# First expert stage: routing of all eight batches moved out of the attention loop into the stage's own head; loads of rows and weights alternate

## The diff under test

Attention no longer normalizes, routes and scatters. It only takes the moments of batches 0 to 6 and, in the last batch, all their deviations at once, into `first_mv` and `first_rstd`, which the experts stage reads. That stage then normalizes, routes and scatters all eight batches, one batch a group, each normalized ahead of the one being placed. In both experts stages the weights of slot 0 alone are loaded before the wait for the scatters, where those of three slots were; after it rows and weights alternate. The finish of an attention half moves from unit 20 to 19.

```diff
 # attention, VectorE
-                        if n == R_MOMENTS - sooner:
-                            r_moments(b - 1)
-                        if n == R_SCALE - sooner:
-                            r_deviation(b - 1)
-                            r_normalize(b - 1, 0, TT // 2)
-                        if n == R_SCALE2 - sooner:
-                            r_normalize(b - 1, TT // 2, TT)
-                        if n == R_CHOOSE - sooner:
-                            r_choose(b - 1)
-                        if n == R_PLACE - sooner:
-                            r_place(b - 1)
+                    elif n == R_MOMENTS:
+                        r_moments(b - 1)
+                        if last:
+                            r_variance()
+                    if last and n == R_SCALE + 1:
+                        r_deviation()
 # attention, GpSimd
-                    if n in R_SCATTER and b >= 2:
-                        r_scatter(b - 2, R_SCATTER.index(n))
-                    if n == R_SCALE2 + 1 and not first:
-                        r_index(b - 1)
 # attention, TensorE
-                        if n == R_TURN - sooner:
-                            r_turn(b - 1, last)
-                        if n == R_LOGITS - sooner:
-                            r_logits(b - 1)
-                        if n == R_RANK - sooner:
-                            r_ranks(b - 1)
...
-        FIN = (20, 2)
+        FIN = (19, 2)
 # experts, SyncE
-            for q in range(SLOTS - 1):
-                weights(0, q, f > 0)
-            sp.wait_ge(s["scat_done"], 16 * TT * (B // 2 + 1) + 16 * NT * f)
-            sp.wait_ge(s["scat_odd"], 16 * TT * (B // 2 - 1))
+            weights(0, 0, f > 0)
+            sp.wait_ge(s["scat_done"], 16 * NT * (f + 1))
             sp.wait_ge(s["fill_done"], 16 * E * (f + 1))
...
-            for q in range(SLOTS - 1):
+            for q in range(SLOTS):
+                if q:
+                    weights(0, q, f > 0)
                 rows(0, q, f > 0)
-            weights(0, SLOTS - 1, f > 0)
-            rows(0, SLOTS - 1, f > 0)
 # experts, GpSimd
-            for g in range(FIRST, NG):
+            for g in range(NG):
 # experts, first stage, VectorE
-                moments(B - 1)
-                variance(NG - 1)
-                deviation(NG - 1)
-                normalize(NG - 1, B - 1)
-                choose(NG - 1)
-                place(NG - 1)
+                normalize(0, 0)
+                normalize(1, 1)
+                choose(0)
+                normalize(2, 2)
+                place(0)
+                choose(1)
+                normalize(3, 3)
+                place(1)
+                moments(7)
+                choose(2)
...
+                choose(6)
+                place(6)
+                choose(7)
+                place(7)
 # experts, first stage, TensorE
-                turn(B - 1)
-                logits(B - 1)
-                ranks(NG - 1)
+                turn(0)
+                logits(0)
+                turn(1)
+                logits(1)
+                ranks(0)
+                turn(2)
+                logits(2)
+                ranks(1)
...
+                turn(7)
+                logits(7)
+                ranks(6)
+                ranks(7)
```

More of the change, by code:

```diff
@@ L58, with attention @@
 EPS_K = 1e-12
-def attention(nc, x, xin, W, xs_dram, fs, keep, w_red, wg, b1, b2):
+def attention(nc, x, xin, W, xs_dram, fs, keep, first_mv, first_rstd, w_red, wg, b1, b2):
     with ExitStack() as ctx:
@@ L141, in attention @@
         before, ones_r, one_row, pref, area = (keep[n] for n in ("before", "ones", "one_row", "pref", "area"))
-        lgx, cnt, w_gate, blank = (keep[n] for n in ("lgx", "cnt", "w_gate", "blank"))
+        w_gate, blank = keep["w_gate"], keep["blank"]
         pS = psum("pS", [P, 4, T])
@@ L185, in attention @@
         TURN, QK, VALUES, SUMS, DECAY = 4, 6, 9, 15, 22
-        FIN = (20, 2)
[L190 to L202, removed]
+        FIN = (19, 2)
+        GATE = {"turn": 13, "copy": 15, "weight": 16, "keep": 17}
+        R_MOMENTS = 8
+        R_DEVIATE, R_SCALE = 20, 21
         def decay_pair(n):
@@ L554, in square, with r_deviation @@
                     .then_inc(s["sq_done"], 1)
[L556 to L569, removed]
+            def r_deviation():
+                at = slice(0, NT - TT)
+                act.wait_ge(fs["rstd_step"], 1)
+                act.activation(first_rstd[:, 2, at], first_rstd[:, 1, at], ACT.Ln).then_inc(fs["rstd_step"], 1)
+                act.wait_ge(fs["rstd_step"], 2)
+                act.activation(first_rstd[:, 3, at], first_rstd[:, 2, at], ACT.Exp, scale=-0.5)\
+                    .then_inc(fs["rstd_step"], 1)
             def off_copy(b, hf):
@@ L590, in batch @@
                     square(b, n)
-                    if not first:
-                        sooner = R_SOONER if last else 0
-                        if n == R_DEVIATE - sooner:
-                            r_deviation(b - 1)
-                        if n == R_TURN - sooner:
-                            r_turned(b - 1)
-                        if n == R_RANK + 1 - sooner:
-                            r_counted(b - 1)
+                    if last and n == R_DEVIATE:
+                        r_deviation()
                     if last:
@@ L864, in r_moments @@
                 dve.wait_ge(s["fin_step"], 10 * c + 10)
-                for i in range(TT):
-                    dve.bn_stats(r_stats[:, i, :], x[:, TT * c + i, :]).then_inc(fs["stat_done"], 1)
+                for i in range(TT * c, TT * c + TT):
+                    dve.bn_stats(r_stats[:, i, :], x[:, i, :]).then_inc(fs["stat_done"], 1)
                 for i in range(TT):
                     dve.wait_ge(fs["stat_done"], 2 * TT * c + i + 1)
-                    dve.bn_aggr(r_mv[:, i, :], r_stats[:, i, :]).then_inc(fs["stat_done"], 1)
@@ L885, in r_normalize @@
[L885 to L910, removed]
@@ new lines, in r_variance, with r_deviation @@
+            def r_variance():
+                at = slice(0, NT - TT)
+                dve.wait_ge(fs["stat_done"], 2 * (NT - TT))
+                dve.tensor_scalar(first_rstd[:, 1, at], first_mv[:, at, 1], EPS_LN, None, ALU.add)\
+                    .then_inc(fs["rstd_step"], 1)
+            def r_deviation():
+                r = first_rstd[:, :, 0:NT - TT]
+                dve.wait_ge(fs["rstd_step"], 3)
+                dve.tensor_tensor(r[:, 2, :], r[:, 3, :], r[:, 3, :], ALU.mult).then_inc(fs["rstd_step"], 1)
+                dve.wait_ge(fs["rstd_step"], 4)
+                dve.tensor_tensor(r[:, 2, :], r[:, 2, :], r[:, 1, :], ALU.mult).then_inc(fs["rstd_step"], 1)
+                dve.wait_ge(fs["rstd_step"], 5)
+                dve.tensor_scalar(r[:, 2, :], r[:, 2, :], -0.5, 1.5, ALU.mult, ALU.add).then_inc(fs["rstd_step"], 1)
+                dve.wait_ge(fs["rstd_step"], 6)
+                dve.tensor_tensor(r[:, 0, :], r[:, 2, :], r[:, 3, :], ALU.mult).then_inc(fs["rstd_ready"], 1)
@@ L965, in batch @@
                     if first:
-                        if n == R_CHOOSE:
+                        if n == GATE["copy"]:
                             gate_turned()
-                        if n == R_PLACE:
+                        if n == GATE["keep"]:
                             gate_weight()
-                    else:
-                        sooner = R_SOONER if last else 0
-                        if n == R_MOMENTS - sooner:
-                            r_moments(b - 1)
-                        if n == R_SCALE - sooner:
-                            r_deviation(b - 1)
-                            r_normalize(b - 1, 0, TT // 2)
-                        if n == R_SCALE2 - sooner:
-                            r_normalize(b - 1, TT // 2, TT)
-                        if n == R_CHOOSE - sooner:
-                            r_choose(b - 1)
-                        if n == R_PLACE - sooner:
-                            r_place(b - 1)
+                    elif n == R_MOMENTS:
[3 more added lines that the diff above has]
+                    if last and n == R_SCALE + 1:
+                        r_deviation()
                     if n == FIN[0]:
@@ L1193, in turn_back @@
                 pe.wait_ge(s["dia_done"], 2 * b + hf + 1)
-                if hf == 0 and b:
-                    pe.wait_ge(fs["pos_step"], 2 * b - 1)
-                    pe.wait_ge(fs["cnt_sb"], b)
-                elif hf == 0:
+                if hf == 0 and isinstance(b, int) and b == 0:
                     pe.wait_ge(fs["wgT_sb"], 5)
@@ L1232, in batch @@
                     if first:
-                        if n == R_TURN:
+                        if n == GATE["turn"]:
                             r_weights()
-                        if n == R_RANK:
+                        if n == GATE["weight"]:
                             r_gate()
-                    else:
-                        sooner = R_SOONER if last else 0
-                        if n == R_TURN - sooner:
```

(100 more changed lines are left out.)

98 lines of the change are left out of this document (9 added, 89 removed).

## The program it belongs to

```python
x = L0_attn_a_x                                    # 8 batches x 512 rows x 128
x = x + attn_a(layernorm(x), W)                    # attention, 16 heads
x = x + ffn(layernorm(x), w_red, wg, w1, b1, w2, b2)
x = x + attn_b(layernorm(x), ...)                  # delta rule
x = x + ffn(layernorm(x), w_red, wg, w1, b1, w2, b2)

def ffn(hidden, w_red, wg, w1, b1, w2, b2):        # 8 experts, one per row
    x = hidden.reshape(-1, 128)
    logits = (x @ w_red) @ (wg / norm(wg)).T
    gates = softmax(logits, axis=1)
    idx = argmax(gates, axis=1)
    h = gelu(einsum('td,edf->etf', x, w1) + b1[:, None, :])
    y = einsum('etf,efd->etd', h, w2) + b2[:, None, :]
    return y[idx[t], t] * gates[t, idx[t]]         # for each row t
```

## Where the time went without the edit

| what | us |
|---|---|
| median of 3 runs | 1151.78 |
| profiled execution, its own time | 1151.33 |
| its span | 1149.5 |
| attention, first magnitude to last sum into x | 36.4 to 421.5 |
| first experts stage, VectorE's moments and deviation of batch 7 | 422.06 to 424.69 |
| same, first transpose of a tile's rows | 449.13 |
| same, last matmul | about 554 |
| second experts stage, first instruction to first transpose of a tile | 959.5 to 1026.3 |

### One profiled run, no edit

How to read it: one execution, slowest core, us unless ns; L and a number is a source line. 1 busy time by engine, 2 the same in 40 slices (tenths; PEclk the granted TensorE clock), 3 DMA queues, 4 the chain that set the end, 5 groups by cost and what they waited for, 6 DMA issues and landing times. The chain is left out here.

```text
span 1149.5 us, 26726 instructions
## 1 busy us (share of the span) xinstructions
PE 853.0 (74%) x9326; PEld 630.0 (55%) x9326; DVE 761.6 (66%) x1722; ACT 536.1 (47%) x1219; POOL 560.9 (49%) x698
## 2 busy tenths in 40 slices
PE   3678888888888753999188999468678574629992
PEld 2455555656555533778124786156556463528781
DVE  7577687786877741222364889999999997612224
ACT  4577677576675722444055220255555531214440
POOL 4466557576575631444550010277777841534442
PEclk9998898798887966999688999878878985559997
DMA  5343141331413004666338400000020110156665
GB/s 161 112 155 98 60 162 46 125 109 59 161 52 119 11 11 139 180 186 185 102 60 106 74 1 0 0 1 0 0 73 0 36 38 10 38 156 171 189 191 165
DMA packets 129207, 101.80 MB, mean 89 GB/s; under 512 B 20640, under 2 KB 116832, under 8 KB 129056
## 3 DMA queue, kind: packets, MB, share of 16 engines
q1 hardware_dynamic: 120080, 87.27, 27.5%
q0 software_dynamic: 5120, 10.53, 2.7%
q10 hardware_dynamic: 3904, 2.61, 0.8%
HBM read 57.98 MB, written 35.45 MB: 81 GB/s over the span
## 5 line engine op out<-in xcount | busy, mean ns | idle before, releaser
L796 DVE TENSOR_SCALAR a_mag<-a_pS 128x1024 int32<-128x1024 int32 (+1 forms) x192 | 180.1, 950 | 65.1 <-PE a_pS L1155 63.2
L553 ACT ACTIVATE a_pw<-a_mag,a_eps_a 128x1024 f32<-128x1024 f32 (+1 forms) x192 | 175.5, 935 | 57.5 <-DVE a_mag L796 52.0
L1439 POOL DMA_INDIRECT ys_dram<-f_yo,f_who x96 | 91.9, 957 | 137.8 <-DVE f_yo L1707 121.1
L416 POOL TENSOR_TENSOR a_pw<-a_pw,a_decay 128x256 f32<-128x256 f32 x128 | 93.1, 728 | 104.7 <-ACT a_pw L553 104.3
L1155 PE MATMUL a_pS<-a_qf,a_kf 64*64 64x192 bf16 (+3 forms) x1536 | 111.2, 270 | 5.0 <-DVE a_mag L796 3.5
L1514 ACT ACTIVATE f_hs<-f_bH,f_bs 128x256 f32<-128x256 f32 x192 | 75.2, 474 | 67.5 <-issue 35.1
L2617 PE MATMUL d_c<-d_pb_p,ident 128*128 128x256 f32 x256 | 72.3, 452 | 41.9 <-POOL d_pb_p L2100 41.9
L1187 PE MATMUL a_pOff<-a_pw,a_vo 128*18 128x64 f32 x3584 | 97.1, 242 | 2.3 <-issue 2.3
L1796 PE MATMUL f_bH<-f_xsT,f_w1s 128*128 128x256 f32 x384 | 94.1, 389 | 0.0
L1692 DVE TENSOR_SCALAR f_ysT<-f_bY,f_bs 128x256 f32<-128x256 f32 x48 | 23.2, 484 | 106.9 <-PE f_bY L1806 87.6
L1806 PE MATMUL f_bY<-f_hs,f_w2s 128*128 128x256 f32 x384 | 90.8, 379 | 0.0
(11 more groups left out here) (395 smaller groups left out, 1837.6 us busy)
## 6 DMA issues: line engine op xcount, KB each, us to landing
parts_scratch<-a_parts SPq DMA_DIRECT2D x32, 384.0 KB
f_w1s<-in_L_ffn_w_dram SPq DMA_DIRECT2D x48, 256.0 KB
f_w2s<-in_L_ffn_w_dram SPq DMA_DIRECT2D x48, 256.0 KB
a_kf<-parts_scratch SPq DMA_DIRECT2D x16, 512.0 KB, 5.7
a_qf<-parts_scratch SPq DMA_DIRECT2D x16, 512.0 KB, 7.7
f_xs<-xs_dram SPq DMA_DIRECT2D x48, 129.0 KB
parts_scratch<-a_parts SPq DMA_DIRECT2D x16, 256.0 KB
xs_dram<-blank ACTq DMA_DIRECT2D x16, 129.0 KB
```

The costliest lines, as they stand in the source:

```text
L416: pool.tensor_tensor(own, own, decay[:, k, m, hf:NP:2, :], ALU.mult)\
L553: act.activation(pw[:, n % 4, 0:N], mag[:, n % 3, 0:N], ACT.Square, bias=eps_a[:, 0:1])\
L796: dve.tensor_scalar(mag[:, n % 3, 0:2 * N].bitcast(I32).rearrange("p (l t) -> p l t", l=2), pS[:, 2 * (n % 2):2 * (n % 2) + 2, 0:N].bitcas ...
L1439: pool.indirect_dma_start(ys_dram[f][:, :], bass.IndirectOffsetOnAxis(ap=who[:, q, a:a + 1], axis=0), yo[:, q, a, :], None).then_inc(ys_ou ...
```

## Timing with the edit

The kernel now needs 0.68% more time.

The changed kernel takes 1157.81 us (median of 11 runs, 1155.16 to 1165.97) against 1151.47 us before (11 runs, 1148.69 to 1154.24) on the same chip. The ratio is 1.0068 with a 95% interval of 1.0049 to 1.0087: slower by 0.7%, 6.3 us by the medians. Of the 11 runs seven took 1155.2 to 1158.8 us and four 1162.0 to 1166.0; the profiled one, 1156.2 us, is one of the seven. Its span is 1154.4 us against 1149.5 before.

A forecast was written before the change was run, and what follows sets the result against it. Attention and the head of the first experts stage were both taken to lie on the path, with no engine full in attention: 1151.8 - 24 + 28 = 1155.8, say 1155 us, range 1143 to 1167 us.

The forecast's parts named there:

- Attention, 24 us forecast: Attention without routing: 3.4 us a batch less for seven batches, 24 us less in all, estimated between 17 and 31.
- a batch that has none: Attention, gates' copy to first finish: batch 0 without routing 17.4 us, batch 1 with it 20.6, so routing costs 3.1 us.
- The side named as the strongest way to a faster kernel: Attention: freeing VectorE's 4.5 and GpSimd's 4 us gives 5 us a batch, head costs 27: 1144 us; over 0.5% faster 0.18.
- Head, 28 us forecast: Head of the first experts stage: 32 scatters instead of four delay the first rows; 28 us more, taken from 27 and 32.
- GpSimd's pace (27 us): Head: scatters 1.3 us apart set the pace, the last ends near 472 us, rows readable about 474 instead of 446.9.
- a chain of transpose, logits and ranks slower than 5.2 us a batch (32 us): Head: last places come at about 467 us, the eight fills land near 479, and the cost is 32 us.
- The first scatter was to start 2.5 us sooner: Head: first scatter starts about 2.5 us sooner, since moments and deviations of batch 0 are ready.
- Loads, 0 us forecast: Both experts stages: alternating loads take prefetched weights away and put rows first; counted 0 for both together.

## Review

### Why the prediction was right in its sum and wrong in both terms

The change took the routing of rows to experts out of attention and did it in the head of the first experts stage. The time forecast was 1155 us with a range of 1143 to 1167; slower by over 0.5% had a chance of 0.40, within 0.5% one of 0.42. Measured were 1157.8 us, slower by 0.7% (1.0068, 1.0049 to 1.0087). The main cause of the outcome is an exchange: with the routing of seven batches gone, attention ends 38.9 us sooner, and the head of the first experts stage, from attention's end to the first layer's matmul, takes 41.0 us longer (70.3 against 29.3 us). That leaves 2.1 us; the rest of the loss of 4.9 us in the traces comes in pieces of under 2 us further on. Both terms were put too small, 24 and 28 us, and their errors, 15 and 11 us, nearly cancel. That the sum came out within 3 us is luck.

**Attention, 24 us forecast, 38.9 measured.** The failed step is the size: the price of the routing was read as the difference between batch 1 and batch 0, "a batch that has none", 3.1 us, raised to 3.4, and taken as the same for seven batches. Batch 0 has no routing, but it is no clean batch. In the changed kernel, where no batch routes, batch 0 takes 18.2 us from the gates' copy to the first finish and batch 1 takes 15.4, so batch 0 carries some 2.7 us of its own, the preparation of the gate's weights among it. The prediction named this and added 0.3 us a batch for it and the scatters together. Measured over whole batches, 47.7 against 42.8 us, the price is 4.9 us in batches 1 to 5. And it is not the same for all: in the last batch the stretch from the second finish of batch 6 to its own got 11 us shorter (38.9 to 28.0). The side named as the strongest way to a faster kernel had this size (5 us a batch, 35 in all), but for the wrong reason, the busy time of VectorE and GpSimd. Runs with parts of the routing show what it is made of. With the scatters alone moved from attention to the head, attention was no shorter (it ended at 421.5 us in both) and the kernel took 1177.3 us. Idle work of the routing's kind, put into the attention of the changed kernel, gave: VectorE's 4.0 us a batch alone 1166.5 us, 1.1 us a batch longer; TensorE's 2.6 us alone 1160.5 us, nothing by the ratio; both 1172.1 us, 2.0 a batch. In the trace with both, attention ends at 396.8 us, so 14 of the 38.9 us came back. The remaining 2.9 us a batch is not in that work. What the changed kernel lacks and these runs don't put back are 1.2 us a batch of ScalarE's, 0.9 us of VectorE's, and the waits from step to step: a transpose that waits for VectorE's rows, a copy that waits for the transpose, logits that wait for the copy, each standing in its engine's queue ahead of attention's own work. In the kernel before TensorE stands idle 1.7 us a batch ahead of its routing transposes and rank products (8.5 us in five batches), and ScalarE 3.7 us a batch ahead of its copies and of the deviation (18.3 us in five batches). That the waits are most of the rest is argued from these rows and by exclusion; no run put them back alone. TensorE's granted clock rose from 0.86 to 0.91 in attention, and attention's own products took 0.9 us a batch less; whether that shortened the batches no run separates either. The finish of a half at unit 19 instead of 20 is no part of it: put back alone it left the kernel at 1159.9 us, ratio 1.0064 (1.0040 to 1.0089).

**Head, 28 us forecast, 38.9 measured to the issue of the first rows.** The prediction had two branches, GpSimd's pace (27 us) and a chain of transpose, logits and ranks slower than 5.2 us a batch (32 us), and took a middle near the first. The second came true and by more: 5.7 us a batch, and 38.9 us in all, with the fills behind the last place holding the rows as that branch has it (last place 433.3 us, fills issued up to 443.6, rows at 446.9). Two steps of it failed. The first scatter was to start 2.5 us sooner; it starts 11.6 us after attention's end in both kernels, because in the new order batch 1 is normalized, transposed and taken to its logits ahead of the ranks of batch 0: 1.1 us of VectorE and 3 us of TensorE in front of them, by the trace. And the chain was thought to be a chain of durations that the scatters beside it leave alone. With the scatters held back it takes 28.7 us for seven rounds, 4.1 us a round, faster than GpSimd's 5.05 us for four scatters; with them beside it takes 40.1 us, in rounds of 4.3 us and pauses of up to 5.7 us more. These 11.4 us are the scatters' doing. Without the pauses GpSimd's pace would have set the head: from its first scatter at 394.2 us 32 scatters of 1.26 us end at 434.6 us, 6 us before they did, and the rows, which with the scatters held back were issued 2.8 us after the last of them, could have been issued near 437 us instead of 446.9. As an estimate from these figures, the pauses cost 6 to 9 us, as much as the whole loss against the kernel before or more.

Copying the counts on VectorE instead of ScalarE moved nothing (1158.2 us), so it is no matter of which engine takes the last step. Why the engines that wait for TensorE go on late beside scatters was not found.

**Loads, 0 us forecast.** Held up to 3 us: the new order of the first loads, put alone into the kernel before, costs 2.2 us (1154.1 us, ratio 1.0019, 1.0007 to 1.0030); the old order, put back alone into the changed kernel, gives nothing back (1158.5 us). What the 0 left out: TensorE has the second tile's transposes ahead of the first tile's layer, and with the alternating order their rows stand behind 512 KB of weights, so the first layer starts 3.7 us after the first transposes where it was 1.7. With the old order the first tile's rows stand behind weights instead, which costs the same in the first stage.

### What to carry to other kernels

Work that is hidden in another stage's gaps is priced by taking it out, or over a whole steady period, never against the first round, which has chores of its own. Busy time is a poor guide to that price: what hid badly here, as far as these runs show, is a chain that goes from engine to engine, since each of its waits stands in a queue; scatters and products that nobody waits for hid for nothing. And when such a chain is moved to a place of its own, it is to be asked what runs beside it there: the transfers that follow from it slowed it by 40%.

### What the runs showed of the hardware

- Indirect scatters from GpSimd, 1.26 us apart, slow other engines' work beside them in this kernel: the chain of places 40.1 us with them and 28.7 without, instruction for instruction the same. In attention the same scatters, four in 48 us, cost nothing measurable.
- How the scatters do it is open: in the long rounds two engines that wait for different products of TensorE go on together, 3.6 to 5.2 us after these products' records end.
- The issue of transfers on another queue can be slowed fourfold: eight fills of 129 KB took 8.1 us to issue beside four scatters, 34.8 us beside 24 scatters without a gap, and 8.4 us in the kernel whose scatters were held until the last place, where they ran beside them too. So it is not the scatters alone: three slots' weights were on SyncE's queue in the slow case, one slot's in the last one, and three slots' with only four scatters in the first. What makes the difference wasn't tested further.
- The end of a record of TensorE need not be when its waiters go on: in the round shown ScalarE went on 3.6 us after the recorded end of the transposes. Whether the record ends early or the signal comes late isn't shown. The Trainium skill, Perfetto Trace Analysis, "Summary: the profiler window per engine type", states for TensorE that the end is estimated and the true one hidden; no row here shows the true end itself.
